# A convolutional block with dynamic kernels: the intermediate x1 stored raw instead of normalised

## What was changed

x1 is stored as it is, group after group, as soon as it has been evicted. The scale 1/std and the bias -mean/std, per channel, are spread over lanes by one matmul, multiplied by the sum of the convolution's weights for the bias, and applied in the mish. As a lane now holds one channel only in one PSUM bank, each mish of two banks becomes two of one bank. The zero padding becomes a padding with the mean: two border rows are stored per image, and at the left and right edges the mean goes into `rt` lanes 30 and 31 at one column, with weights that sum over the rows of a column; the convolution contracts over 32 lanes instead of 30. The z extremes and the statistics are also put in another order, and the scratch in DRAM is cleared at the start.

```diff
@@ -117,9 +114,11 @@
         w2 = sb("w2", [P, 2, TAPS, 32])
         wl = sb("wl", [P, P])
         wls = sb("wls", [P, P])
-        avg = sb("avg", [P, 4, P])
+        avg = sb("avg", [P, 5, P])
         ident = sb("ident", [P, P])
-        bcol = sb("bcol", [P, 6])
+        bcol = sb("bcol", [P, 46])
+        mix = sb("mix", [P, 8])
+        scale1, bias1 = sb("scale1", [P, GROUPS]), sb("bias1", [P, 3, GROUPS])
         zero = sb("zero", [P, 129])
         expo = sb("expo", [P, 2])
         bnx, bn1 = (sb(n, [P, PAIRS, 6]) for n in ("bnx", "bn1"))
@@ -210,18 +211,12 @@
 
             return 16 * R_DMAS * sum(len(windows(v % STEPS)) for v in range(t % 2, t + 1, 2))
 
-        def landed_n(img, j):
-
-            dmas = [sum(len(n_parts(k, p)) for p in range(4)) for k in N_ORDER]
-            place = range(j % N_SLOTS, N_PARTS, N_SLOTS)
-            return 16 * (img * sum(dmas[m] for m in place) + sum(dmas[m] for m in place if m <= j))
-
-        def n_parts(k, p):
-
-            row = 64 * (k // 2) + 16 * p + 8 * (k % 2) + 1
-            if k == N_PARTS - 1 and p == 3:
-                return [(0, 32, 0, 3, row), (0, 16, 3, 1, row + 6), (16, 16, 3, 1, 0)]
-            return [(0, 32, 0, 4, row)]
+        def x1_parts(g, p):
+
+            row = 64 * g + 16 * p + 1
+            if (g, p) == (3, 3):
+                return [(0, 32, 0, 7, row), (0, 16, 7, 1, row + 14), (16, 16, 7, 1, 0)]
+            return [(0, 32, 0, 8, row)]
 
         def out_parts():
 
@@ -308,14 +303,27 @@
 
             def middle(t, n):
                 if n is not None:
-                    for j, k in enumerate(N_ORDER):
-                        sp.wait_ge(n_made, n * N_PARTS + j + 1)
+                    at = (n % XSLOTS) * BLOCKS
+                    for g in range(4):
+                        sp.wait_ge(l0_used, (n * 4 + g + 1) * 2)
                         for p in range(4):
-                            for lane, lanes, b, chunks, row in n_parts(k, p):
+                            for lane, lanes, b, chunks, row in x1_parts(g, p):
                                 dst = n_scr[row + 1:row + 2, :]
-                                sp.dma_start(bass.AP(dst.tensor, dst.offset, [[PAD, lanes], [2 * ROW_N, chunks], [1, PAD]]),
-                                             n_stage[32 * p + lane:32 * p + lane + lanes, j % N_SLOTS, b:b + chunks, :]
-                                             ).then_inc(n_stored[j % N_SLOTS], 16)
+                                first_b = at + GROUP * g + b
+                                sp.dma_start(bass.AP(dst.tensor, dst.offset + 1, [[PAD, lanes], [2 * ROW_N, chunks], [1, SIDE]]),
+                                             xt[32 * p + lane:32 * p + lane + lanes, first_b:first_b + chunks, 1:SIDE + 1]
+                                             ).then_inc(x1_stored[g], 16)
+                    sp.wait_ge(mean_made, (n + 1) * 2)
+                    for row in (0, SIDE + 1):
+                        dst = n_scr[row:row + 1, :]
+                        sp.dma_start(bass.AP(dst.tensor, dst.offset + 1, [[PAD, CHANNELS], [1, SIDE]]), vs[0:CHANNELS, :]).then_inc(mean_stored, 16)
+                    sp.wait_ge(mean_stored, (n + 1) * 32)
+                    for lane, column in ((30, 0), (31, SIDE - 1)):
+                        for g in range(GROUPS):
+                            src = n_scr[0:1, g * GROUPS * PAD + SIDE:]
+                            dst = rt[32 * g + lane:32 * g + lane + 1, :, :, :].rearrange("p a b (c w) -> p (a b c) w", w=PAD)
+                            sp.dma_start(dst[:, :, column:column + 2],
+                                         bass.AP(src.tensor, src.offset, [[0, 8], [PAD, GROUPS], [1, 2]])).then_inc(mean_in, 16)
 
             def late(t):
                 for half in range(2):
@@ -333,7 +343,7 @@
         @block.gpsimd
         def _(pool):
             fills = [(zero[:, :], 0.0), (expo[:, :], -0.5), (euler[:, :], EULER), (ft[0][:, :, :, :], 0.0), (ft[1][:, :, :, :], 0.0),
-                     (near_t[:, :, :], 0.0), (near_b[:, :, :], 0.0)]
+                     (near_t[:, :, :], 0.0), (near_b[:, :, :], 0.0), (rt[:, :, :, :], 0.0)]
             for k, (tile, value) in enumerate(fills):
                 nc.gpsimd.memset(tile, value).then_inc(const_made, 1)
                 pool.wait_ge(const_made, k + 1)
@@ -347,9 +357,11 @@
                 t = i * STEPS + d
                 need(pool, f_summed, 4 * (t - 1))
                 for half in (1, 0):
-                    if d < 2:
-                        for j in ((range(3, 6), range(0, 3))[half] if d == 0 else range(6, N_PARTS)):
-                            pool.wait_ge(n_stored[j % N_SLOTS], landed_n(i, j))
+                    if d == 0:
+                        for g in ((0, 3), (1, 2))[half]:
+                            pool.wait_ge(x1_stored[g], (i + 1) * X1_DMAS[g] * 16)
+                        if half == 0:
+                            pool.wait_ge(mean_stored, (i + 1) * 32)
                     for g in range(GROUPS):
                         for s in windows(d):
                             src = n_scr[half * (SIDE // 2) + WINDOW * s:half * (SIDE // 2) + WINDOW * s + 10, g * GROUPS * PAD:]
@@ -419,6 +431,9 @@
 
             def conv1_ready(i, d, half, turn):
                 t = i * STEPS + d
+                if d == 0:
+                    pe.wait_ge(coef1_ready, i + 1)
+                    pe.wait_ge(mean_in, (i + 1) * 2 * GROUPS * 16)
                 pe.wait_ge(r_loaded[half][turn][t % 2], loaded(t))
                 need(pe, ft_made, 2 * t + (turn if half == 0 else 0))
                 need(pe, fb_made, 2 * t + (2 if half == 0 else turn))
@@ -428,8 +443,8 @@
                 n = len(windows(d))
                 kind = 0 if half == 0 else n == 1 and 2 or 1
                 row = 32 * (2 * turn + a)
-                done = nc.tensor.matmul(psum[32 * g:32 * g + 32, a, 0:SIDE * n], w1[row:row + 30, kind, :],
-                                        rt[row:row + 30, 2 * (t % 2):2 * (t % 2) + n, half, g * PAD:g * PAD + SIDE], start=True, stop=True)
+                done = nc.tensor.matmul(psum[32 * g:32 * g + 32, a, 0:SIDE * n], w1[row:row + 32, kind, :],
+                                        rt[row:row + 32, 2 * (t % 2):2 * (t % 2) + n, half, g * PAD:g * PAD + SIDE], start=True, stop=True)
                 if (a, g) == (1, GROUPS - 1):
                     done.then_inc(f_summed, 1)
 
@@ -525,6 +540,10 @@
                         last = nc.tensor.matmul(small_h[32 * c:32 * c + 32, 8:9], w0s[0:32, k, :], gsh[0:32, 0:1], start=(k == 0), stop=(k == 5))
                 last.then_inc(bias0_ready, 1)
 
+            def head_mix(n):
+                pe.wait_ge(mix_ready, n + 1)
+                nc.tensor.matmul(small_h[:, 16:24], avg[:, 4, :], mix[:, :], start=True, stop=True).then_inc(mix_spread, 1)
+
             def tail_logit(t):
                 pe.wait_ge(ti_made, (t + 1) * STEPS)
                 pe.wait_ge(pool_ready, t + 1)
@@ -649,13 +668,21 @@
                             if g == 3:
                                 layer2(t, 2 * part, 0)
                                 layer2(t, 2 * part + 1, 0)
-                if n is not None:
-                    group_stats(n, 1, small_h, mvh, (0,))
                 if t is not None:
                     if n is not None:
                         pe.wait_ge(l0_used, (n + 1) * 8)
                     tail_bias(t)
-                    for k in range(4, PAIRS):
+                    layer2(t, 4, 0)
+                    layer2(t, 5, 0)
+                if n is not None:
+                    group_stats(n, 1, small_h, mvh, (0,))
+                if t is not None:
+                    layer2(t, 6, 0)
+                    layer2(t, 7, 0)
+                if n is not None:
+                    head_mix(n)
+                if t is not None:
+                    for k in range(8, PAIRS):
                         layer2(t, k, 0)
 
             def late(t):
@@ -667,6 +694,13 @@
                 groups_y(t)
                 swap(t)
 
+            for g in range(GROUPS):
+                rows = slice(32 * g, 32 * g + 32)
+                nc.tensor.matmul(psum[rows, 6, 0:96], bcol[rows, 13:45], w1[rows, :, :].rearrange("p k m -> p (k m)"), start=True, stop=True)
+                for kind in range(3):
+                    last = nc.tensor.matmul(psum[rows, 6, 96 + kind:97 + kind], w1[rows, kind, :], bcol[rows, 45:46], start=True, stop=True)
+            last.then_inc(w1_summed, 1)
+            pe.wait_ge(w1_made, 2)
             head_groups(0)
             head_bias(0)
             phases(features, middle, late)
@@ -683,9 +717,11 @@
                 act.wait_ge(f_summed, 4 * t + turn + 3)
                 if turn == 0:
                     need(act, ab_summed, 2 * (t - 1))
-                nc.scalar.activation(ft[t % 2][:, 2 * turn:2 * turn + 2, 0:n, 1:SIDE + 1],
-                                     psum[:, 0:2, 0:SIDE * n].rearrange("p a (s w) -> p a s w", w=SIDE),
```

(91 more changed lines are left out.)

## The computation

```python
x = x + _L0_conv_ref(_gn(x), weight)            # x1, a circular 3x3 convolution
n = _gn(x)                                      # (x1 - mean) / sqrt(var + 1e-5), per group of 2 channels
xs = n.reshape(B * C, 1, H, W)
f = mish(conv2d(xs, W1, b1))                    # 1 -> 4 features, 3x3, zero padding
top, bot = f[:, :, :H2], f[:, :, H2:]
ker = conv2d(relu(conv2d(bot, Wred, bred)), Wspan, bspan)
top_inv = (patches(top) * ker[:, None]).sum(axis=2)
shuffled = concatenate([top_inv, roll(bot, -1, axis=1)], axis=3)
out = mish(conv2d(shuffled, W2, b2))            # 64 -> 16 channels
x = x + n * sigmoid(channel_conv(mean(out)))    # then layers 2 and 3
```

## Where the time went without the edit

| | |
|---|---|
| median of 3 runs | 5254.78 us (5242.18 to 5255.61) |
| the profiled execution | 5245.86 us, span 5244.0 us |
| TensorE matmul busy | 4485.3 us (86%) |
| VectorE busy | 2402.8 us (46%) |
| ScalarE busy | 2227.0 us (42%) |
| GpSimd busy | 2542.7 us (48%) |
| mean granted TensorE clock | 0.934 of full speed |

### Its profile

One profiled execution on the slowest core, in us unless ns is written; L12 is line 12 of the kernel. 1 busy time (PEld: TensorE's weight loads), 2 busy tenths in 40 slices (PEclk: granted clock), 3 DMA queues, 4 the chain that ended last, 5 costly groups with the idle time before them and its releaser, 6 DMA issues. The chain is left out here.

```text
span 5244.0 us, 175053 instructions
## 1 busy us (share of the span) xinstructions
PE 4485.3 (86%) x78352; PEld 1726.2 (33%) x78352; DVE 2402.8 (46%) x4450; ACT 2227.0 (42%) x2977; POOL 2542.7 (48%) x4107
## 2 busy tenths in 40 slices
PE   3898979889798897989989798897988979889894
PEld 1332323333233332323323233332333323333231
DVE  2236354453634536444453544536445364443636
ACT  2335354343543535444343543435434354443533
POOL 3527346182552827437173461826527264371741
PEclk8999989999898998989989899998989989899996
DMA  4837748385583847848377483866837568383761
GB/s 113 181 106 188 203 118 210 106 181 167 142 216 96 198 130 173 214 104 203 106 180 195 118 214 106 173 171 140 220 94 173 155 162 220 96 191 114 186 173 32
DMA packets 592618, 821.68 MB, mean 157 GB/s; under 512 B 146752, under 2 KB 477312, under 8 KB 591872
## 3 DMA queue, kind: packets, MB, share of 16 engines
q0 software_dynamic: 222720, 471.08, 39.2%
q1 hardware_dynamic: 369152, 339.40, 23.1%
HBM read 400.40 MB, written 134.78 MB: 102 GB/s over the span
## 5 line engine op out<-in xcount | busy, mean ns | idle before, releaser
L356 POOL DMA_DIRECT2D rt<-normalised x2688 | 1527.1, 572 | 429.9 <-DMA normalised<-near_t 270.1
L458 PE MATMUL psum<-ft,wab 32*32 32x512 f32 x33792 | 1577.2, 584 | 90.8 <-issue 47.9
L505 PE MATMUL psum<-near_t,w 128*32 128x512 f32 x5760 | 1443.3, 605 | 35.6 <-ACT psum L710 13.9
L505 PE MATMUL psum<-near_b,w 128*32 128x512 f32 x5664 | 1444.8, 606 | 10.4 <-issue 10.3
L431 PE MATMUL psum<-rt,w 30*32 30x512 f32 x11264 | 1006.6, 622 | 219.5 <-DMA rt<-normalised 156.5
L368 POOL DMA_DIRECT2D near_b<-fb x1056 | 586.0, 576 | 978.8 <-PE psum L505 942.4
L458 PEld LDWEIGHTS psum<-ft,wab 32*32 32x32 f32 x33792 | 695.2, 103 | 589.5 <-issue 457.1
L862 DVE TENSOR_TENSOR qt<-psum,qt 128x2048 f32<-128x2048 f32 (+1 forms) x176 | 386.2, 2195 | 964.9 <-PE psum L458 955.1
L867 DVE TENSOR_TENSOR ti<-psum,qt 128x2048 f32<-128x2048 f32 (+1 forms) x176 | 386.3, 2195 | 719.9 <-PE psum L458 660.7
L633 PE MATMUL psum<-xt,wls 128*128 128x512 f32 x1024 | 622.1, 717 | 108.4 <-ACT yt L746 75.1
L686 ACT ACTIVATE ft<-psum,bcol 128x1024 f32<-128x1024 f32 (+1 forms) x352 | 378.4, 1075 | 741.4 <-PE psum L431 741.1
(11 more groups left out here) (125 smaller groups left out, 3867.7 us busy)
## 6 DMA issues: line engine op xcount, KB each, us to landing
rt<-normalised POOLq DMA_DIRECT2D x2688, 120.7 KB, 5.1
near_b<-fb POOLq DMA_DIRECT2D x1056, 128.0 KB
near_t<-ti SPq DMA_DIRECT2D x1040, 128.0 KB
xt<-x_dram SPq DMA_DIRECT2D x512, 128.0 KB
normalised<-near_t SPq DMA_DIRECT2D x496, 129.0 KB, 2.9
out_dram<-xt SPq DMA_DIRECT2D x496, 128.0 KB
out_dram<-xt SPq DMA_DIRECT2D x16, 112.0 KB
normalised<-near_t SPq DMA_DIRECT2D x16, 96.8 KB, 2.3
```

Of the source, the lines that this page charges most:

```text
L356: pool.dma_start(rt[32 * g:32 * g + 30, 2 * (t % 2) + s % 2, half, 0:GROUPS * PAD - 2], bass.AP(src.tensor, src.offset, [[ROW_N, 10], [1, ...
L458: done = nc.tensor.matmul(psum[32 * c:32 * c + 32, 4 + g, 0:SIDE * n], wab[32 * g:32 * g + 32, int(n == 1), part, dx, :], ft[t % 2][32 * g ...
L505: last = nc.tensor.matmul(bank[rows:rows + 32, :], w2[:, kind, tap, :], ring[:, at:at + 2, dx:dx + SIDE], start=(k == 0), stop=(k == TAPS ...
```

## Measured

Faster: a run takes 0.78% less time than it did.

The changed kernel took 5206.52 us (median of 6 runs, 5199.06 to 5223.76) against 5251.09 us before (6 runs, 5242.18 to 5260.68): a ratio of 0.9922, 95% interval 0.9904 to 0.994, 45 us won. Its profiled execution took 5208.44 us (span 5206.6 us, mean granted clock 0.94, against 0.934 before).

A forecast was written before the change was run, and what follows sets the result against it. The prediction took TensorE in the feature steps and a chain of waits at each change of image to set the time: 5254.8 - 72 + 14 + 30 = 5227 us, rounded down to 5224 us, range 5178 to 5276.

The forecast's parts named there:

- The gain at the change of image: At each later change of image, top matmuls start earlier: 4.3 us for each of 15 images, 65 us won.
- the 2.1 us wait before the bottom matmuls: TensorE's wait before an image's first convolution matmuls; claimed to go, 2.1 us.
- the transfers of the border mean: Two more transfers before the first convolution; claimed to hide behind the z extremes on VectorE.
- The wait itself: TensorE's wait for the x1 read-back: 156.5 us, 18.7 at the first image, 9.2 us or less per later image.
- The start: Before the first image's convolution: claimed a gain of 7 us.
- The cost of the split mish: Each 1024-column mish becomes two scaled ones of 512: +0.33 us, 232 us of ScalarE work, mostly in idle time.
- 14 us for the steady steps: Second convolution group waiting for the mish in steady steps: 0.04 us for 352 gates, 14 us lost.
- 30 us for the first steps: First three steps of an image, where ScalarE also evicts y: 2 us per image, 15 times, 30 us lost.
- The slack of 0.39 us in a steady step: Second convolution group starts 0.39 us after the mish ended; claimed that this slack just about holds.
- The rounding by 3 us: Sum of 5227 us rounded down to 5224, as shorter waits should raise the granted clock.

## Afterwards

### Why the prediction was right in the main, and wrong at the start

**What decided it: the store of x1 off the chain.** Before, x1 had to have its statistics, be normalised and be stored (20 us of transfers, from 8 to 28 us after the last eviction) before it could be read back, and TensorE waited 156.5 us for that over the run. Raw x1 can be stored while layer 0 still runs, and the wait for the read-back fell to 13.0 us, all at the first image; in the other images the first top mish began 4.0 us sooner after the last eviction. With the store of x1 held back until the statistics were known, the kernel took 5383.8 us: 177 us slower than the changed one and slower than the kernel before. (The mean rows were stored ahead of x1 there and GpSimd issued the border columns, the eight small transfers that put the mean at the left and right edges, so that only the store was late.) That kernel has no normalising pass either and keeps the new order of the z extremes, so neither of these is enough for the gain. That 177 us is more than the 45 us the change won fits the traces: the kernel before began its store earlier (8.3 us after the last eviction, 10.7 us in that run) and stored first the rows that are read first: its read-back began at 17.2 us, that run's at 27.1 us.

**The gain at the change of image: right, and nearly in size, with one step wrong.** The prediction took 4.3 us for each of 15 images, 65 us, as the top matmuls would be stopped next by layer 2's coefficients, and these (the scale and bias of layer 2 for the image before) would come 1.3 us earlier. The traces show 4.0 us from the last eviction to the first top mish (36.05 us to 32.05 us), 60 us; the top matmuls do wait for those coefficients now (1.38 us, released by `cst`), which came 1.2 us earlier. The step that missed is that the 2.1 us wait before the bottom matmuls would go and the transfers of the border mean hide behind the z extremes (VectorE's minima and maxima of layer 2). The prediction counted the two mean rows and not the eight transfers of the border columns behind them. These put 1.18 us before the bottom matmuls at one change of image, where 2.11 us had stood, and the matmuls began only 0.4 us earlier. With the columns issued from two queues the matmuls followed the last z matmul with no gap, 1.2 us earlier, and the first y of each image came 1.4 us earlier. The wait itself was also read a little too high: 25.6 us of the 156.5 us fell at the first image, not 18.7, so each later image had 8.7 us and not 9.2 us to win at most.

**The start: the wrong sign.** The prediction had 7 us won there. The first image's x1 was complete 7.6 us later than before (87.9 against 80.3 us), since GpSimd waited for the clearing of the DRAM scratch before it made the first 1/std; with that wait moved behind it, the first convolution began at 99.66 us and not at 107.67 us (103.1 us before). Behind that, the first image's chain was 5.8 us shorter. In all the first top mish came 1.8 us later than before, and with the wait moved it came 6.2 us earlier (109.33 against 115.57 us): the 7 us were there, but for the wait. The error was to price the shortened chain and not to put the clearing, a new transfer of 4.1 MB with a wait in GpSimd's program ahead of its first task, on the path of the start.

**The cost of the split mish: right in kind, over-sized.** A mish of two banks became two of one bank, and the prediction charged 14 us for the steady steps, where the next convolution group waits for it, and 30 us for the first steps, where ScalarE also evicts y, layer 2's output of the image before: 44 us. With one mish for both banks again (the second bank then has the first one's scale and bias, a wrong result at the same work) the kernel took 5191.4 us, and an image 1.3 us less, so the split costs 15 to 19 us; the intervals of the two kernels overlap, so the size is rough. The mishes grew by 234.5 us, 171 us of it by the split, and most of that went into idle time. The 30 us for y is the term that was too large: TensorE's wait for y rose from 75.1 us to 81.8 us, and without the split it is 76.5 us. What the split cost in the steady steps by itself can't be told from the scatter between traces.

The slack of 0.39 us in a steady step did not hold as the prediction read it. From the end of the first bottom mish of a step to the next convolution group it was 0.39 us in the median before and 0.15 us with the split, and it was under 0.2 us in 29% of the steps before and in 92% now. As gaps of 0.15 us follow a mish that the group waits for, only some 0.24 us was to spare, by this estimate, for a mish that takes 0.34 us longer; the group now starts as soon as the mish is out. That cost little, since TensorE was busy with the spans (the matmuls with `Wspan`, L473) meanwhile.

The mish of 1024 columns took 1166 ns on the mean with a scale column and 1075 ns without, 91 ns more. The Trainium skill, in "ScalarE: Activation LUTs", section "What ACT_TABLE_LOAD costs", puts a per-partition scale or bias operand at about 93 ns an instruction. The traces agree.

**The sum.** By the traces: -60 us at the changes of image, 7.6 - 5.8 = +1.8 us at the start, +1.4 us in each of 16 images' other parts (22 us), together -36 us; the two profiled spans differ by 37.4 us and the medians by 45 us. The prediction had -28 us, and 5224 us after rounding, with a gain at the start too high by 9 us, one at the changes of image too high by 5 us, and a loss in the steps too high by some 20 us. That its number came within 18 us of the measured one owes something to luck, as these errors partly cancel. Of the 1.4 us in the other parts of an image the split accounts for at most 0.9 us, by the trace without it (282.85 us against 283.75 us, and 282.34 us before); other kernels with the split took 283.1 to 284.3 us there, so the rest lies within the scatter and stays open. The rounding by 3 us was for a higher granted clock: it was 0.940 in the profiled execution against 0.934, and what that gave in time wasn't tested. The new order of the z extremes, which the prediction did not price, makes no difference that can be measured: with the old order the kernel took 5203.67 us.

### What to carry to other kernels

When a result must be normalised before it goes through memory, ask whether the raw value can be sent while its statistics are made and the scale applied where it is consumed; what is won is the transfer's time up to the next thing that waits, here 4.0 us per image, where TensorE had waited 8.7 us for the read-back. A new small transfer that hangs on the statistics can become that next thing, so count its issues one after another. Work put at the start of a program is free only if no engine waits for it ahead of its first task on the path.

### What the runs showed that was not expected

- Eight transfers of 0.2 KB each took SyncE 5.56 us to issue, 0.70 us each, and the convolution began about 1.7 us after their last packet (18.04 us and 19.78 us after the last eviction of x1 at the first image). Issued four and four from two queues, 3.08 us and 2.71 us side by side, their last packet landed 18.8 us after that eviction and not 21.8 us (means of images 1 to 15), and they no longer held TensorE. The Trainium skill, in "Trainium Kernel Development and Optimization", section "Key Constraints", says that issuing from several engines at once saves only the sequencer's issue time, since all use the same 16 DMA engines; here that issue time was what counted, and the trace agrees.
- A wait that the profile names "issue" can hide a transfer: the 1.18 us before the convolution was shown as "issue" in the changed kernel, and so were 12.19 us in the kernel with only the store held back.
- The split mish gave ScalarE 171 us more work, 3.3% of the run, and cost 15 to 19 us, and the order of VectorE's work could be changed so that its z extremes ended 2.6 us later per image, with no change of time that could be measured.
